# Attention and experts on one core: two heads projected directly, set-up spread over later heads

### What does this kernel compute?

```python
xn = _layernorm(x)
# attention
xq = jnp.einsum('btd,hrd->bthr', xn, Q)
xk = jnp.einsum('bud,hrd->buhr', xn, K)
scores = jnp.einsum('bthr,buhr->bthu', xq, xk) / sqrt(dim)
attn = jax.nn.softmax(scores, axis=3)
a = jnp.einsum('bthu,bud,hde->bte', attn, xn, VO)
# experts: each token goes to the best of 8, at most 320 tokens each
combine, dispatch = _top1_gate(tokens, wg, capacity)
dispatched = jnp.einsum('sec,sm->ecm', dispatch, tokens)
h = jax.nn.relu(jnp.einsum('ecm,emf->ecf', dispatched, w1) + b1[:, None, :])
expert_out = jnp.einsum('ecf,efm->ecm', h, w2) + b2[:, None, :]
combined = jnp.einsum('sec,ecm->sm', combine, expert_out)
out = x + a + combined
```

### Which lines change?

The queries and keys of heads 0 and 1 are projected with weights that hold each head twice (W_twice), so that ScalarE and VectorE write them straight into the operand tiles. Q and K are loaded in two halves. The normalising, transposing and splitting of batches 1 to 3 moves to quads 1 and 2, logits and places to quads 2 and 3, the scatter to quads 3 and 4, and the experts from quad 3 to quad 5. These stages use bank M[0], so the next head's first maxima wait until it is read. The inverse square root is a power on GpSimd. The values product reads xa of its batch, and the copy xa_cur goes. The sum of a head into acc moves from VectorE to GpSimd, with two y_sb tiles. Quads 0 to 5, 8, 12 and 15 are written out; the others stay loops.

```diff
-    EXPERTS_AT = 3
+    PER_BATCH = H // 4
+    EXPERTS_AT = 5
+
+    WRITTEN_OUT = set(range(EXPERTS_AT + 1)) | {b * PER_BATCH for b in range(B)}
+    DIRECT = 2
...
-        xa_cur = sb("xa_cur", [P, 2, NT, D], fp32r)
...
+        W_twice = p_lo[1][:, 0:2, :].rearrange("d a t -> d (a t)").rearrange("d (s i h two r) -> d s i h two r", s=2, i=2, h=DIRECT, two=2)
         o_sb = [sb(f"o_sb{i}", [D, T]) for i in range(2)]
         rden = sb("rden", [P, NT])
-        y_sb = sb("y_sb", [P, NT, D])
...
-        WT = [OUT[1], OUT[0], M[0], M[1]]
-        XT = [SCbank[0], OUT[0], SCbank[2], SCbank[3]]
+        WT = [OUT[1], OUT[0], M[0], M[0]]
+        DIRECT_K = [SCbank[1], OUT[0][:, :]]
+        DIRECT_Q = [SCbank[2], SCbank[3]]
+        XT = [SCbank[0], M[0], M[0], M[0]]
 
         def proj_bank(s):
 
-            return SCbank[s.n + 1] if isinstance(s.n, int) and s.n < 3 else OUT[1][:, :]
+            return M[0][:, :] if isinstance(s.n, int) and s.n == 3 else OUT[1][:, :]
...
-            for b in range(B):
+            def load_x(b):
                 sp.dma_start(acc[:, b, :, :], x_v[:, b, :, :]).then_inc(x_in[b], 16)
-                if b == 0:
-                    sp.dma_start(qk_raw[:, 0, :, :], Q.rearrange("(g two) r d -> (two r) g d", two=2)).then_inc(qk_raw_in, 16)
-                    sp.dma_start(qk_raw[:, 1, :, :], K.rearrange("(g two) r d -> (two r) g d", two=2)).then_inc(qk_raw_in, 16)
+
+            def load_qk(i):
+                g = slice(i * 4, i * 4 + 4)
+                sp.dma_start(qk_raw[:, 0, g, :], Q.rearrange("(g two) r d -> (two r) g d", two=2)[:, g, :]).then_inc(qk_raw_in[i], 16)
+                sp.dma_start(qk_raw[:, 1, g, :], K.rearrange("(g two) r d -> (two r) g d", two=2)[:, g, :]).then_inc(qk_raw_in[i], 16)
+
+            load_x(0)
+            load_qk(0)
+            load_x(1)
+            load_qk(1)
+            load_x(2)
+            load_x(3)
...
+            queries, keys = Step(0, 2), Step(0, 3)
+            sp.wait_ge(lo_ok, 1)
+            for s, half in ((queries, 0), (keys, 1)):
+                lay_out_queries(s, half, queries)
+                lay_out_low_queries(s, half, queries)
+            sp.wait_ge(lo_ok, 2)
+            for s, half in ((queries, 0), (keys, 1)):
+                lay_out_keys(s, half, keys)
+                lay_out_keys_again(s, half, keys)
+
+            for part in steps(sp, one):
+                if part == (2, 0):
+                    sp.wait_ge(zero_ok, 16)
+                    sp.dma_start(b1_raw, b1.rearrange("e (n f) -> (e n) f", f=P)).then_inc(bias_in, 16)
+                    sp.dma_start(b2_sb[:, :, :], b2.rearrange("(o e) m -> o e m", o=1).to_broadcast([P, E, D])).then_inc(bias_in, 16)
+                    load_w1(0)
+                elif part == (2, 1):
+                    for q in range(2):
+                        load_w2(q, q)
+                elif part == (EXPERTS_AT - 1, 2):
+                    sp.wait_ge(scattered, 16 * TILES)
+                    for q in range(2):
+                        load_rows(q, q)
+                    load_w1(1)
+                elif part == "experts":
+                    expert_io(0, 0, behind=False)
+                    expert_io(1, 1)
+                    with sp.Fori(1, E // 2 - 1) as i:
+                        for q in range(2):
+                            expert_io(i * 2 + q, q)
+                    expert_io(E - 2, 0, ahead=False)
+                    expert_io(E - 1, 1, ahead=False, second=False)
+                    store_rows(E - 1, 1)
+                elif part == (QUADS - 1, 3):
+                    for b in range(B):
+                        sp.wait_ge(rows_added, b + 1)
+                        sp.wait_ge(acc_ok, (b + 1) * H)
+                        sp.dma_start(out_v[:, b, :, :], acc[:, b, :, :]).then_inc(stored, 16)
...
+            inverse_root(0, 0, NT)
+            pool.wait_ge(xn_ok, NT)
+            for i in range(2):
+                pool.memset(negmax[i][:, :, :].bitcast(fp32), 0.0).then_inc(pad_ok, 1)
+
             for i in range(4):
                 pool.memset(q_ml[i][0:R, :].bitcast(fp32), 0.0).then_inc(pad_ok, 1)
-                pool.memset(k_1h[i][0:R, :].bitcast(fp32), 0.0).then_inc(pad_ok, 1)
-            for i in range(2):
-                pool.memset(negmax[i][:, :, :].bitcast(fp32), 0.0).then_inc(pad_ok, 1)
-            pool.wait_ge(pad_ok, 10)
...
-            def load_tokens(b):
-                for half in range(2):
-                    if b > 0 and half == 0:
-                        pool.wait_ge(shift_made, b * H + 2)
-                    elif b > 0:
-                        pool.wait_ge(o_made, b * H)
-                    tiles = slice(half * 2, half * 2 + 2)
-                    pool.dma_start(xa_cur[:, :, tiles, :].bitcast(fp32), xa[:, b, :, tiles, :].bitcast(fp32))\
-                        .then_inc(xa_cur_in[half], 16)
-
...
+            def one(quad, k, batch):
+                s2 = Step(quad, k - 2)
+                if s2.real():
+                    b = s2.b if isinstance(s2.n, int) else batch
+                    pool.wait_ge(y_ok, s2.n * 2 + 2)
+                    if s2.at_least(1):
+                        pool.wait_ge(acc_ok, s2.n)
+                    pool.tensor_tensor(acc[:, b, :, :], acc[:, b, :, :], y_sb[s2.par][:, :, :], ALU.add).then_inc(acc_ok, 1)
+
+            for part in steps(pool, one):
+                if part == (1, 2):
+                    inverse_root(1, NT, TILES)
+                    pool.wait_ge(scale_ok, 1)
+                    normalise(1)
+                elif part == (1, 3):
+                    normalise(2)
+                elif part == (2, 0):
+                    normalise(3)
+                elif part == (2, 1):
+                    low_tokens(1)
+                elif part == (2, 2):
+                    low_tokens(2)
+                elif part == (2, 3):
+                    low_tokens(3)
...
+                elif part == (3, 2):
+                    pool.wait_ge(zero_ok, 16)
+                    pool.wait_ge(idx_ok, 3)
+                    scatter(0)
+                elif part == (3, 3):
+                    scatter(1)
+                elif part == (4, 0):
+                    scatter(2)
+                elif part == (4, 1):
+                    scatter(3)
...
+            def twice_high(i):
+                act.wait_ge(w_made, i + 1)
+                act.activation(W_twice[:, 0, i, :, :, :], WT[i][:, 0:P].rearrange("d (h r) -> d h r", h=2)
+                               .unsqueeze(2).to_broadcast([D, 2, 2, R]), ACT.Copy).then_inc(twice_hi, 1)
...
+            def direct_keys(h, made):
+
+                act.wait_ge(direct_made, made)
+                act.activation(k_1h[h][R:P, :], DIRECT_K[h][R:P, :], ACT.Copy).then_inc(direct_hi, 1)
+                act.activation(k_hl[h][0:R, :], DIRECT_K[h][0:R, :], ACT.Copy).then_inc(direct_hi, 1)
+
+            def direct_queries(h, made):
+                act.wait_ge(direct_made, made)
+                act.activation(q_hh[h][:, :], DIRECT_Q[h][:, :], ACT.Copy).then_inc(direct_hi, 1)
...
+            act.wait_ge(const_step, 1)
+            act.activation(unused[:, :], zeros[:, 0:1], ACT.Exp)
+            for i in range(2):
+                twice_high(i)
+                w_high(i)
             high_tokens(0)
-
-            act.activation(xa[:, 0, 0, :, :], xn[:, 0:NT, :], ACT.Copy).then_inc(xa_hi_ok, 1)
-
-            def one(quad, k):
+            direct_keys(0, 1)
+            direct_queries(0, 2)
+            direct_queries(1, 3)
+            direct_keys(1, 4)
+            project_high(Step(0, 2))
...
                     w_high(3)
+                elif part == (1, 2):
                     act.wait_ge(wg_in, 16)
                     act.activation(wg_r[:, 0, :], wg_sb[:, :], ACT.Copy).then_inc(wg_hi_ok, 1)
-                    root(1, NT, TILES)
-
-                    act.activation(unused[:, :], ln[:, 0, 0:1], ACT.Exp)
-                    act.wait_ge(scale_ok, 1)
-                    for t in range(NT, TILES - NT):
-                        act.activation(xn[:, t, :], acc[:, t // NT, t % NT, :], ACT.Identity,
-                                       bias=ln[:, 2, t:t + 1], scale=ln[:, 3, t:t + 1]).then_inc(xn_rest_ok, 1)
-                elif part == "tokens":
-                    for b in range(1, B):
-                        high_tokens(b)
-                elif part == "logits":
-
-                    act.wait_ge(xn_last_ok, NT)
-                    act.activation(xa[:, 1:B, 0, :, :].rearrange("p b n d -> p b (n d)"),
-                                   xn[:, NT:TILES, :].rearrange("p (b n) d -> p b (n d)", n=NT), ACT.Copy).then_inc(xa_hi_ok, 1)
-                elif part == "weights":
-                    weights_high(0, 0)
-                elif part == "places":
-
+                elif part == (2, 0):
+                    high_tokens(1)
+                    high_rows(1)
+                elif part == (2, 1):
+                    high_tokens(2)
+                    high_rows(2)
```

(210 more changed lines are left out.)

438 lines of the change are left out of this document (210 added, 228 removed).

### Where does the old version spend its time?

The page is one execution under the profiler, slowest core; times in us unless marked ns, Lnnn a source line. Parts: engine busy times, 40 slices in busy tenths (PEclk is TensorE's granted clock), DMA queues, the critical chain, the costliest instruction groups (busy, mean ns, idle before and its releaser), DMA issues.

```text
span 563.8 us, 10988 instructions
## 1 busy us (share of the span) xinstructions
PE 533.5 (95%) x2761; PEld 442.2 (78%) x2761; DVE 473.5 (84%) x830; ACT 411.0 (73%) x745; POOL 95.5 (17%) x114
## 2 busy tenths in 40 slices
PE   3649999999999999999999999999999999999996
PEld 3438788887998888888888888888888888888884
DVE  6745899997655999999999999999999999999983
ACT  2734788884213888888888888888888888888885
POOL 6330787001211845000000020000000110000000
PEclk9676999999999999999999999999999999999999
DMA  5796866563555566555555565555555655555600
GB/s 149 188 234 165 186 170 164 123 149 92 151 140 147 161 162 155 126 123 121 122 122 128 130 167 130 130 125 123 121 124 121 164 124 122 124 130 130 147 22 19
DMA packets 63861, 76.59 MB, mean 136 GB/s; under 512 B 8896, under 2 KB 36576, under 8 KB 63840
## 3 DMA queue, kind: packets, MB, share of 16 engines
q1 hardware_dynamic: 62176, 72.14, 54.3%
q0 software_dynamic: 1664, 4.20, 2.3%
HBM read 11.29 MB, written 4.72 MB: 28 GB/s over the span
## 4 chain that ended last, share of the span: by engine, by line
PE 91%; DVE 3%; DMA 3%; SPq 1%; issue 1%; ACT 1%; ACTq 0%
PE M L1014 10%; PE OUT L1042 10%; PE SC L1027 10%; PE OUT L1041 10%; PE SC L1028 10%; PE OUT L1043 10%; PE OUT L1071 10%; PE OUT L1102 3%; PE OUT L1103 3%; PE OUT L1104 3%; PE OUT L1168 2%; PE M L1168 2%; DMA w_cur<-W 2%; PE M L1087 1%; DMA qk_raw<-in_L_attn_K 1%; PE SC L1157 1%
## 5 line engine op out<-in xcount | busy, mean ns | idle before, releaser
L823 DVE TENSOR_REDUCE negmax<-M 128x1 fp32r<-128x512 f32 x256 | 170.2, 685 | 33.7 <-PE M L1014 30.1
L668 ACT ACTIVATE probs<-SC 128x1024 f32<-128x1024 f32 x128 | 133.2, 1041 | 73.2 <-PE SC L1028 73.2
L832 DVE TENSOR_TENSOR p_lo<-probs,p_hi 128x1024 fp32r<-128x1024 f32 x128 | 155.3, 1213 | 2.0 <-ACT p_hi L677 1.9
L677 ACT ACTIVATE p_hi<-SC 128x1024 fp32r<-128x1024 f32 x128 | 133.9, 1046 | 0.0
L1014 PE MATMUL M<-k_hl,q_hh 128*128 128x512 f32 x256 | 98.9, 428 | 5.1 <-DMA k_hl<-lo_made 3.8
L1027 PE MATMUL SC<-q_hh,k_hl 128*128 128x512 f32 x256 | 101.5, 397 | 0.2 <-issue 0.2
L1028 PE MATMUL SC<-q_ml,k_1h 128*128 128x512 f32 x256 | 101.0, 395 | 0.0
L1042 PE MATMUL OUT<-p_hi,xa_cur 128*128 128x512 f32 x252 | 99.9, 396 | 0.0
L1041 PE MATMUL OUT<-p_hi,xa_cur 128*128 128x512 f32 x252 | 99.5, 395 | 0.0
L1043 PE MATMUL OUT<-p_lo,xa_cur 128*128 128x512 f32 x252 | 99.3, 394 | 0.0
L661 ACT ACTIVATE y_sb<-OUT,rden 128x128 f32<-128x128 f32 x256 | 80.3, 374 | 2.7 <-DVE rden L839 2.6
(11 more groups left out here) (168 smaller groups left out, 564.6 us busy)
## 6 DMA issues: line engine op xcount, KB each, us to landing
q_hh<-hi_made SPq DMA_DIRECT2D x124, 128.0 KB, 2.3
k_hl<-hi_made SPq DMA_DIRECT2D x62, 128.0 KB, 2.3
k_hl<-lo_made SPq DMA_DIRECT2D x62, 128.0 KB, 2.4
q_ml<-lo_made SPq DMA_DIRECT2D x62, 128.0 KB, 2.4
k_1h<-hi_made SPq DMA_DIRECT2D x62, 128.0 KB, 2.4
w_cur<-W SPq DMA_DIRECT2D x60, 128.0 KB, 2.0
w_cur<-in_L_ffn_w SPq DMA_DIRECT2D x16, 256.0 KB, 3.0
xa_cur<-xa POOLq DMA_DIRECT2D x8, 256.0 KB, 2.6
```

The lines of the kernel that those rows point to most:

```text
L668: act.activation(probs[half][:, :], SC[half][:, :], ACT.Exp, scale=SCALE)
L677: act.activation(p_hi[s.par][:, half * 2:half * 2 + 2, :].rearrange("p n t -> p (n t)"), SC[half][:, :], ACT.Exp, scale=SCALE).then_inc(p_ ...
L823: dve.tensor_reduce(negmax[s1.par][:, j % 2, j // 2 * 32:j // 2 * 32 + 1], M[j % 2][:, :], AX.X, ALU.max, negate=True).then_inc(max_ok, 1)
L832: dve.tensor_tensor(lo, probs[half][:, :], hi.bitcast(fp32), ALU.subtract).then_inc(p_lo_ok, 1)
```

### How fast was the old version?

| | before |
|---|---|
| measured time | 564.54 us |
| span of the profiled execution | 563.8 us |
| TensorE busy | 533.5 us (95%) |
| VectorE busy | 473.5 us (84%) |
| ScalarE busy | 411.0 us (73%) |
| GpSimd busy | 95.5 us (17%) |
| TensorE busy in 30 to 40 us | 2.12 us |
| granted clock in 20 to 30, 30 to 40, 40 to 50, 50 to 60 us | 0.57, 0.77, 0.50, 0.88 |
| TensorE busy and granted clock in 200 to 300 us | 100.00 us, 1.00 |

### What was expected?

TensorE was taken to set the time, so an earlier start of its steady pitch counts: 22 us gained, less work and waits given back, net 15; 564.5 - 15 + 0.6 = 550.1, said as 550 us, range 543 to 557.

### Did it help?

Change in run time: +2.4%.

| | before | after |
|---|---|---|
| measured time, median | 564.25 us (563.38 to 565.69, 4 runs) | 578.07 us (576.25 to 579.54, 4 runs) |
| span of the profiled execution | 563.8 us | 577.7 us |
| TensorE busy | 533.5 us | 540.6 us |
| VectorE busy | 473.5 us | 448.8 us |
| GpSimd busy | 95.5 us | 232.2 us |

The kernel became slower: the ratio of after to before is 1.0245, with a 95% interval of 1.0216 to 1.0273. The forecast was 550 us.

The account below looks back on a forecast made before the run.

Parts of the forecast that it names:

- What bounds the kernel: Steady heads: TensorE sets the time, with a pitch of 7.34 us per head that the change does not make cheaper.
- The gain at the start: Before the steady pitch: first maxima at 13 instead of 19, head 0's output products near 38 instead of 59.71, 22 us gained.
- About 2 us of waits on the shared bank: Between steady heads: waits on bank M[0] give back about 2 us, including colliding VO, zero-fill and lay-out transfers under heads 2 to 5.
- The experts cost the same later on: Experts block, moved to a later quad: its cost was claimed unchanged, with no term in the sum.
- The clock: Start of the kernel: the steps of heads 0 and 1 still run partly at half clock; logits 6.7 us there, 3.4 at full.
- The strongest way to the other side: All heads: GpSimd's serial work delays sums, its additions slow VectorE; 0.3 us per head, 19 us over 62, 568 us; slower: 0.04.
- 0.6 us for the end: Tail of the kernel: the sum into acc on GpSimd takes 1.28 us, so the tail grows by 0.6 us.

### Why the kernel became slower, and where the prediction failed

The main cause is where the moved work was put in the programs of engines that work in order. The set-up of batches 1 to 3 stood at the end of VectorE's and ScalarE's steps, between one head's last piece and the maxima that TensorE needs next, and the experts' inputs were asked for behind other transfers. With the same set-up inside the same steps (its inverse root one step earlier), the experts' transfers ahead of the lay-out and their first weights split early, the kernel took 563.83 us instead of 578.07. Before the change it took 564.25. So these places account for the whole 13.8 us by which the kernel had become slower, though not for the 14 us that it was forecast to gain.

Point by point, with heads told by ScalarE's copy of their values (head 0 at 56.94 us before and 40.18 after the change):

- **What bounds the kernel: right.** TensorE's pitch per head was forecast to stay, and it did: 7.34 us before, 7.30 us after.
- **The gain at the start: right in kind, too large in size.** 22 us were expected up to head 0's output products, from 59.71 to about 38. They came at 42.71, so the gain was 17.0 us. The first maxima came at 13.55, where 13 had been said. Behind them the sum had left out new waits: 2.6 us for the second head's keys from VectorE, and 3.6 us for a weight split that holds M[0], the bank of the maxima.
- **"About 2 us of waits on the shared bank": this step failed.** The forecast gave back some 7 us between the heads, 5 of TensorE's own products and 2 of waits. From head 0 to head 17 it was 21.8 us, so all but TensorE's products came to some 16 us instead of 2. The products were sized well, 5.6 us: the 32 logit products took 3.6 us at full clock, from 126.68 to 130.3 us. But the waits were counted on one bank only, and not at VectorE. One head step with the inverse root took 11.80 us, because VectorE stood 2.42 us for a power on GpSimd, TensorE then stood 2.68 us, and its clock fell behind that; four steps with statistics took 7.9 to 8.1 us each; three steps with token transposes took about 2 us too much each. With all of them moved inside the step, the heads of the statistics took 2.5 us less, that of the inverse root 4.1 us, and those of the tokens and what follows 3.4 us.
- **"The experts cost the same later on": this step failed.** The forecast put nothing for their move. They cost 52.9 us instead of 44.9. The first expert's weights were split only at the last step ahead of the experts, the second expert's load waits for that split, and SyncE then issued the lay-out of two heads, 197.16 to 203.5 us, ahead of the third expert's rows. With the lay-out issued behind the experts' transfers alone the kernel took 576.05 us; with the first expert's weights split earlier too it took 571.35 us, and the experts' stretch was back to its length (59.4 us, 59.5 before).
- **The clock.** Part of the cost of the longest stalls came after them. Behind the 2.68 us stall the granted clock of the stretch 80 to 90 us was 0.83, and in 200 to 220 us, behind the waits of the experts, 0.74. In single rows behind the first stall TensorE's products go from 0.39 to 0.63 us each, their length at the 1.2 GHz level; that cost about 1.6 us. The forecast had only the first two steps partly at half clock. The shorter waits for the tokens, 1.46 us each, left the granted clock at 1.00 in 100 to 120 us.
- **The strongest way to the other side, GpSimd's sums stretching every head by 0.3 us to a total of 568 us: not what happened,** though that time was on the right side of the kernel before. The pitch did not change, and with the sums put back on VectorE the kernel took 578.99 us, no better. In that run the experts' stretch was 1.6 us shorter and the end 1.0 us, but heads 22 to 24, where GpSimd added the experts' rows earlier than in the changed kernel, took 1.9 us more. The forecast had 0.6 us for the end, from an addition of 1.28 us in place of 0.69 us; it was 1.0 us.

Even with the work so placed, the change only breaks even. In that run the start gained 16.6 us against the kernel before; 11.8 us of it were paid back between heads 0 and 17 (137.7 instead of 125.9), 2.4 us in the experts, and 1.0 us at the end. That leaves a gain of 1.4 us between the two profiled executions, less than the executions of one kernel differ among themselves (560.73 to 566.96 us). Which part of the 11.8 us could still go was not tried; some 5.6 us of it are TensorE's own products, which no placing removes. Part of the rest is of the same kind: VectorE's six operations on the logits still stand ahead of the next maxima in that run, from 131.93 to 133.71 us. So it is not shown that dealing the set-up out costs nothing by itself.

### What carries over to other kernels?

In this kernel, work taken out of a serial start and dealt over a steady pipeline was free only where the engine that did it would otherwise have waited; look, per step, for the instruction that the bounding engine waits for next, and keep moved work and every wait for a third engine behind it. Take one milestone per iteration from both traces and subtract: it shows in a table which stretch gained and which lost. When a stage moves, move what feeds it with the same lead, in every engine's program and in the order in which transfers are issued.

### What was not expected of the hardware?

The power on GpSimd over 128x12 elements took 2.31 us, and 3.22 us in the run where it overlapped VectorE's p_lo; before the change, ScalarE's square root over 128x12 had taken 0.21 us.

GpSimd's sum of 128x512 took 1.28 us when VectorE was quiet, at the end, and 1.98 us on average over all heads; VectorE's own took 0.67 us. These two rows of the changed kernel's timeline overlap:

```profile
303.56 1.22 DVE L891 TENSOR_TENSOR p_lo<-probs,p_hi 128x1024 fp32r<-128x1024 f32 x1
...
303.85 2.07 POOL L554 TENSOR_TENSOR acc<-acc,y_sb 128x512 f32<-128x512 f32 x1 [5.25 <-ACT y_sb L701]
```

VectorE ends at 304.78, and GpSimd 1.14 us later, about what the sum takes alone, as if it had stood until then. With the sums back on VectorE and GpSimd adding the experts' rows, it went the other way in one place: GpSimd's addition held from 275.33 to 276.95, VectorE's p_lo started at 275.73 and took 2.32 us, ending 1.10 us after GpSimd, where 1.21 us is its length before the change. The Trainium skill, "SBUF — State Buffer", section "SBUF: two separate sides", says that VectorE and GpSimd share one pair of ports under an exclusive lock; an operation of VectorE with two inputs in SBUF and one of GpSimd that reads SBUF exclude each other, and whoever starts first holds the pair for its whole instruction. The rows fit this, with 1.14 and 1.10 us left to do once the other engine was through.

With GpSimd's sums VectorE's p_lo grew too, from 1.21 to 1.30 us on average. The steady heads did not wait for either, as their pitch shows; in the place just named TensorE did wait, 0.83 us.
